# A two-layer perceiver on one core: routers joined to the self layers' ends, expert weights in two waits, a threshold search by four bits, a query evicted behind the key

## The chip, the cores and the metric

The program runs on one core of one Trainium2 chip, as one launch. The metric is the device time of a run in microseconds (us). A core has TensorE (matrix products, with weight loads of their own), VectorE, ScalarE and GpSimd (elementwise work), and SyncE, which here only starts transfers. Each works through its own queue in order, and semaphores order them against each other. Products go to PSUM, a small memory of eight banks of 2 KB per partition; everything else is read from and written to the on-chip SBUF of 128 partitions, or to device memory by DMA.

## The reference

The input x is 32 x 64 tokens of 256 numbers, the context 32 x 256 rows. Six steps add to x, each from its normalised value:

```python
x = x + _L0_xattn_ref(_layernorm(x, axis=-1), ctx_1024, ctx_1024, ...)        # 16 heads, 64 x 256 scores per batch
x = x + _L0_attn_ref(_layernorm(x, axis=-1), ...)                             # self attention, 64 tokens
x = x + _L0_ffn_ref(_layernorm(x, axis=-1), L0_ffn_auxfree_bias, L0_ffn_router_w, L0_ffn_w1, L0_ffn_w2)
x = x + _L1_xattn_ref(_layernorm(x, axis=-1), ctx_1024, ctx_1024, mask_1x1xSxS2_ff0, mask_BxS2_ik0, ...)
x = x + _L1_attn_ref(_layernorm(x, axis=-1), ...)                             # causal
x = x + _L1_ffn_ref(_layernorm(x, axis=-1), L1_ffn_Ws, L1_ffn_bs, L1_ffn_W1, ...)
```

The two expert layers route in different ways. In the first each token picks its experts, in the second each expert picks its tokens:

```python
# L0: every token takes its 2 best of 8 experts, hidden width 256
biased = logits + auxfree_bias
_, idx = jax.lax.top_k(biased, 2)
# L1: every expert takes its k = 2048 / 8 = 256 best tokens, hidden width 1024
route_prob = jax.nn.softmax(xf @ Ws + bs, axis=-1).T
route_vals, routes = jax.lax.top_k(route_prob, k)
```

## The kernel before

x stays in SBUF as NT = 16 tiles of 128 tokens (`m.x`). Each of the six steps is a set of functions, one per engine, that the engines run one after the other: `cross_*`, `self_*`, `router_*` and `mix0_*` for the first layer, then `cross_*` (now masked), `self_*`, `router_*` and `mix1_*`. The order on an engine is the order of the code; what holds an engine up is a `wait_ge` on a semaphore. Loops over tiles are partly unrolled and partly hardware loops (`Fori`).

**Cross layer.** `cross_scalar` evicts, for each tile of two batches (b, b + 1), key and query from PSUM and takes the exponentials bank by bank (`exps`). In the masked layer the order in a tile's second half is: exponentials of banks 0 and 1, key (L339), exponentials of bank 2, query (L332), exponentials of bank 3, then pT evictions (`second_turns`, L361). TensorE's `output` of the previous tile (L262) shares its bank with the query and waits for the query's eviction; the product (L248) waits for the pT evictions; VectorE's `context` (L472 to L476) waits for the product, and VectorE's `output` (L487) for TensorE's.

**Self layer's end and router.** `self_vector` ends with the context of the last tile, the statistics of tiles 14 and 15 and their outputs. `start_vector` normalises two router tiles there. `rstd_gpsimd` (L91) makes the reciprocal deviations of tiles 0 and 1, and, when the last moments are there, of tiles 2 to 15 in one instruction. `router_vector` then normalises tile by tile into four slots (`y_slot`: m.y and m.z, L101). A slot is free when TensorE has turned it and SyncE's store of it (`store_y`, L1378 and L1528) has landed. `router_tensor` turns a tile (L1047, two transposes), ScalarE evicts it into `m.yT_all` (L1089), and per group of four tiles TensorE multiplies the router's 128x8 weights with 512 tokens (L1057). The logits come out as 8 rows of tokens, ScalarE evicts them (L1093), and 16 transposes (L1079) put them into token rows for VectorE (L1119).

**First expert layer.** `mix0_*` runs 39 tiles of 128 gathered rows, in pairs. TensorE does `hidden` for two tiles (L1247), turns the gathered rows of the next pair (L1238) and does `out` for two tiles (L1256). VectorE's `weights` copies the tile's expert weights into a slot, w1 (L1324) and w2 (L1325), with one semaphore behind both, `weights_ready`, which `hidden` waits for. In `four` these copies stand behind the slot's output copy (L1333).

**Second expert layer.** After the softmax, `mix1_threshold_vector` finds for each expert the bit pattern of its 256th largest probability, from the top, two bits in a round: 15 rounds, each comparing 3 candidates x 16 tiles x 8 experts (L1444), summing over tiles (L1446), a TensorE count over the 128 partitions (L1589), and updates (L1449 to L1454, L1443). Then `mix1_slots_vector` gives every chosen token a slot, and for each expert an index pass (VectorE one-hots L1503, TensorE L1604) gives the list for GpSimd's gather (L1557). TensorE runs the index passes of experts 0, 1 and 2, then turns expert 0's rows (L1613) and starts its hidden (L1625).

## Time and profile before

| what | us |
|---|---|
| median of three runs | 1291.91 (1291.16 to 1296.08) |
| the profiled execution | 1291.98 |
| its span | 1289.5 |
| TensorE busy, share of the span | 1090.1 (85%) |
| VectorE | 817.3 (63%) |
| ScalarE | 703.7 (55%) |
| GpSimd | 437.7 (34%) |
| TensorE in 1100 to 1150 | 9.35 |

TensorE is busy for most of the span as its records count, but these overlap in part, and the share says little of a single stage. The stages stand in time as follows: first cross layer to about 310, first self layer to 458, router to 480, routing and first expert layer to 600, masked cross layer to about 915, causal self layer to 1068, router to 1091, search and slots to 1141, index passes and second expert layer to the end. A row of the timeline is: start, duration, engine, line, operation, out<-in, shapes, count; in brackets the idle time before it and what ended it. TensorE shows a float32 product as two records, and rows named PEld are its weight loads. PEclk is the granted clock of TensorE as a share of 2.4 GHz.

### The profile page before, as it was taken

The numbers are of one execution on the slowest core, as the hardware profiler recorded it, in microseconds if no ns is written. First come the engines' busy times: TensorE is split into PE (matmuls) and PEld (weight loads), VectorE is DVE, ScalarE is ACT, GpSimd is POOL, SyncE is SP. The second block draws the span as 40 slices with busy tenths as digits, with TensorE's granted clock in tenths as the row PEclk, the third lists the DMA queues.
The fourth block names the chain that finished last, engine by engine and source line by source line (L and its number), as shares of the span: only waits on it lengthen the run. The fifth ranks groups of instructions, "written<-read, shape, count | busy, mean of one in ns | idle before, by whom it ended". The sixth has DMA issues, their size and how long they took to land.

```text
span 1289.5 us, 35553 instructions
## 1 busy us (share of the span) xinstructions
PE 1090.1 (85%) x12292; PEld 893.9 (69%) x12292; DVE 817.3 (63%) x2765; ACT 703.7 (55%) x2799; POOL 437.7 (34%) x550
## 2 busy tenths in 40 slices
PE   6999999996699864997999999999689975059996
PEld 5878888885588723875777877788577762038885
DVE  4677767774377646443688888887478874773200
ACT  4766676663599822221666666766299982002231
POOL 1212121211766413443455454454233330012331
PEclk9999999998899996999799999999899998559998
DMA  6350101001000011333222222224000004003561
GB/s 206 122 195 24 33 24 33 26 17 34 2 2 1 2 67 44 111 114 90 67 67 63 76 71 75 58 81 155 2 2 2 0 2 133 0 26 113 175 192 20
DMA packets 49720, 81.41 MB, mean 63 GB/s; under 512 B 7504, under 2 KB 39536, under 8 KB 46704
## 3 DMA queue, kind: packets, MB, share of 16 engines
q1 hardware_dynamic: 43168, 66.87, 15.5%
q0 software_dynamic: 6480, 13.57, 4.5%
q8 instruction: 46, 0.75, 0.2%
q14 instruction: 26, 0.21, 0.1%
HBM read 66.79 MB, written 13.63 MB: 62 GB/s over the span
## 4 chain that ended last, share of the span: by engine, by line
PE 43%; DVE 19%; ACT 15%; issue 15%; POOL 5%; DMA 1%; DVEq 1%; POOLq 0%; SPq 0%; ACTq 0%
ACT sb_probs L353 7%; ACT sb_probs L823 6%; PE aux L1625 5%; PE scores L1636 4%; PE scores L235 4%; PE aux L207 4%; PE aux L1247 3%; PE aux L248 3%; PE aux L200 3%; PE scores L221 3%; PE aux L262 3%; DVE sb_probs L447 2%; PE scores L1256 1%; POOL sb_qbd L989 1%; PE scores L699 1%
## 5 line engine op out<-in xcount | busy, mean ns | idle before, releaser
L353 ACT ACTIVATE sb_probs<-sb_probs,sb_neg_max 128x256 f32<-128x256 f32 x256 | 127.0, 500 | 92.4 <-DVE sb_neg_max L453 92.4
L353 ACT ACTIVATE sb_probs<-scores,sb_neg_max 128x256 f32<-128x256 f32 x256 | 118.1, 485 | 57.8 <-DVE sb_neg_max L438 57.8
L572 POOL TENSOR_TENSOR sb_inv_rows<-sb_inv_sum,sb_shapes 128x256 f32<-128x256 f32 x64 | 39.5, 616 | 294.0 <-DVE sb_inv_sum L481 294.0
L235 PE MATMUL scores<-sb_shapes,sb_probs 128*128 128x128 f32 x1024 | 132.2, 276 | 7.5 <-ACT sb_probs L353 7.2
L235 PEld LDWEIGHTS scores<-sb_shapes,sb_probs 128*128 128x128 f32 x1024 | 114.5, 141 | 25.4 <-ACT sb_probs L353 16.0
L207 PE MATMUL aux<-sb_proj,sb_ctx_slots 128*128 128x256 f32 x512 | 131.5, 380 | 0.0
L200 PE MATMUL aux<-sb_ctx_slots,sb_proj 128*128 128x256 f32 x512 | 127.5, 393 | 0.4 <-DMA sb_ctx_slots<-in_ctxT 0.4
L200 PEld LDWEIGHTS aux<-sb_ctx_slots,sb_proj 128*128 128x128 f32 x512 | 94.6, 194 | 21.6 <-issue 10.9
L464 DVE COPY sb_pT<-scores 128x512 f32<-128x512 f32 x128 | 82.2, 683 | 35.1 <-PE scores L235 35.1
L207 PEld LDWEIGHTS aux<-sb_proj,sb_ctx_slots 128*128 128x128 f32 x512 | 92.5, 191 | 10.4 <-issue 0.7
L447 DVE CUSTOM_DVE_ANT_0 sb_probs<-scores,sb_add_mask 128x256 f32<-128x256 f32 x256 | 93.9, 421 | 0.0
L823 ACT ACTIVATE sb_probs<-sb_shifted,sb_neg_tile_max 128x64 f32<-128x64 f32 x256 | 85.1, 333 | 2.4 <-DVE sb_neg_tile_max L880 1.8
L438 DVE TENSOR_REDUCE sb_neg_max<-scores 128x2 f32<-128x512 f32 x128 | 79.5, 683 | 10.5 <-PE scores L221 10.5
L673 PE MATMUL aux<-sb_yT,sb_proj 128*128 128x128 f32 x512 | 70.3, 294 | 15.5 <-DVE sb_V L896 10.3
L221 PE MATMUL scores<-sb_K,sb_qbd 32*128 32x256 f32 x1024 | 78.5, 409 | 5.2 <-ACT sb_K L339 2.6
L673 PEld LDWEIGHTS aux<-sb_yT,sb_proj 128*128 128x128 f32 x512 | 64.4, 205 | 22.3 <-DVE sb_V L896 11.1
L361 ACT ACTIVATE sb_pT<-scores 128x512 f32<-128x512 f32 x128 | 72.3, 596 | 13.5 <-PE scores L235 13.3
L996 POOL TENSOR_TENSOR sb_inv_rows<-sb_tile_inv,sb_shapes 128x512 f32<-128x512 f32 x32 | 33.6, 1049 | 125.5 <-DVE sb_tile_inv L885 125.5
L248 PE MATMUL aux<-sb_pT,sb_V 128*32 128x128 f32 x2048 | 70.4, 276 | 6.4 <-issue 5.7
L823 ACT ACTIVATE sb_probs<-scores,sb_neg_tile_max 128x64 f32<-128x64 f32 x256 | 75.8, 356 | 0.0
L1678 ACT ACTIVATE sb_yT_all<-aux,sb_cols 128x256 f32<-128x256 f32 x64 | 30.3, 474 | 80.1 <-PE aux L1625 80.1
L248 PEld LDWEIGHTS aux<-sb_pT,sb_V 128*32 128x32 f32 x2048 | 51.7, 110 | 28.8 <-issue 26.6
(228 smaller groups left out, 2513.7 us busy)
## 6 DMA issues: line engine op xcount, KB each, us to landing
sb_ctx_slots<-in_ctxT SPq DMA_DIRECT2D x64, 256.0 KB, 3.4
sb_w<-in_mix_w SPq DMA_DIRECT2D x16, 1024.0 KB, 6.9
sb_keep_drop<-mask_rows SPq DMA_DIRECT2D x32, 256.0 KB, 3.6
o_rows<-sb_pT SPq DMA_DIRECT2D x39, 128.0 KB, 1.9
sb_w<-in_mix_w SPq DMA_DIRECT2D x2, 2048.0 KB, 7.7
sb_proj<-in_proj SPq DMA_DIRECT2D x3, 1024.0 KB, 6.3
y_rows<-sb_y SPq DMA_DIRECT2D x16, 128.0 KB, 1.7
y_rows<-sb_z SPq DMA_DIRECT2D x16, 128.0 KB, 1.7
```

Of the source, the lines that this page charges most:

```text
L200: last = nc.tensor.matmul(m.ring[0][:, g * S2:(g + 1) * S2], L.wk[:, d, g * P:(g + 1) * P], m.ctxT[:, slot, d, :], start=d == 0, stop=d == ...
L207: last = nc.tensor.matmul(m.ring[1][:, k * D:(k + 1) * D], m.ctxT[:, slot, d, k * P:(k + 1) * P], L.wv[:, d, :], start=d == 0, stop=d == D ...
L221: last = nc.tensor.matmul(m.scores[:, j * 512 + g * S2:j * 512 + (g + 1) * S2], m.qbd[rows, 0, c, g, :], m.K[rows, c, g, :], start=True, s ...
L235: last = nc.tensor.transpose(m.scores[:, r * 512 + n * P:r * 512 + (n + 1) * P], m.probs[:, c, 2 * r + j, k * P:(k + 1) * P], m.ident[:, :])
L248: nc.tensor.matmul(m.context[32 * j:32 * j + 32, g * P:(g + 1) * P], m.V[:, c, k, 32 * p:32 * p + 32], m.pT[:, p // 2, p % 2, k, :], start ...
L353: last = nc.scalar.activation(m.probs[:, c, p, :], source, ACT.Exp, bias=m.neg_max[:, c, 2 * j + g:2 * j + g + 1], accum_out=m.row_sum[:, ...
L361: nc.scalar.activation(m.pT[:, r, :, :, :], m.scores[:, r * 512:(r + 1) * 512], ACT.Identity).then_inc(s.pT_second_ready, 1)
L438: nc.vector.tensor_reduce(m.neg_max[:, c, 2 * j:2 * j + 2], bank, AX_X, ALU.max, negate=True).then_inc(s.max_ready, 1)
L447: nc.vector.tensor_tensor_reduce(out=m.probs[:, c, g * PG + j, :], in0=m.scores[:, j * 512 + g * S2:j * 512 + (g + 1) * S2], in1=m.add_mas ...
L464: nc.vector.tensor_copy(m.pT[:, r, :, :, :], m.scores[:, r * 512:(r + 1) * 512]).then_inc(s.pT_first_ready, 1)
L673: last = nc.tensor.matmul(m.bank[QK][:, at + g * P:at + (g + 1) * P], weight[:, d, g * P:(g + 1) * P], m.yT[:, odd, d, :], start=d == 0, s ...
L823: last = nc.scalar.activation(m.probs[:, odd, p, c * S:(c + 1) * S], source, ACT.Exp, bias=m.neg_tile_max[:, odd, k:k + 1], accum_out=m.ti ...
```

## The change

Six edits. (1) The router's start moves into the self layer's functions: GpSimd makes the reciprocal deviations in four steps (tiles 0 to 11 before the last tile's scale, then 12 and 13, 14, 15), VectorE normalises tiles 0, 1 and 2 around the last context, TensorE turns tiles 0 and 1 before the last output. (2) The router turns tiles into four PSUM banks, and the logits of each tile are made at once with the turned tile as the stationary operand and the 128x8 router weights streamed, so that tokens are rows; the group passes, the ScalarE evictions of logits and the 16 small transposes go. (3) w1 and w2 of an expert tile have a semaphore each; w1 is copied when `hidden` of the same slot is done, and tile 1's rows are turned behind hidden 0. (4) The search takes four bits in a round: each partition holds one of 16 guesses for one of 8 experts, the probabilities of all 2048 tokens are spread over the partitions by copies and 16 transposes, and each of 8 rounds compares and counts 2048 columns in one instruction (L1441). (5) The third index pass moves into expert 0's hidden. (6) In the masked cross layer the query is evicted right behind the key. The Gelu table of the last layer is loaded before its first use.

```diff
@@ cross_scalar, tile
         if not last and L.masked:
             key(b + 2, 0)
+            query(t + 1)
         exps(b + 1, 1, range(2, 3))
-        if not last:
+        if not last and not L.masked:
             query(t + 1)
@@ self_tensor
     tile(NT, 0, "end")
+    for t in range(2):
+        router_turn(nc, pe, m, following, router, t)
     pe.wait_ge(s.x_done, NT - 1)
     output(NT - 1)
@@ self_vector
-    start_vector(nc, dve, m, following)
+    router_norm(nc, dve, m, following, 0)
+    router_norm(nc, dve, m, following, 1)
     context(NT - 1)
+    router_norm(nc, dve, m, following, 2)
     stats(NT - 2)
@@ self_gpsimd
     tile(NT - 2, 0, "last but one")
+    router_rstd(nc, pool, m, following, 0)
     tile(NT - 1, 1, "last")
@@ router
+STEPS = (0, 12, 14, 15, NT)
...
+def router_turn(nc, pe, m, L, s, t):
+
+    pe.wait_ge(m.norm.y_ready, L.ys + t + 1)
+    if t >= 4:
+        pe.wait_ge(s.yT_ready, L.round * NT + t - 3)
+    at = t % 4 * 512
+    for d in range(DC):
+        last = nc.tensor.transpose(m.scores[:, at + d * P:at + (d + 1) * P], y_slot(m, t % 4)[:, d * P:(d + 1) * P],
+                                   m.ident[:, :])
+    last.then_inc(s.yT_in_psum, 1)
...
         for d in range(DC):
-            last = nc.tensor.matmul(m.ring[2][0:E8, :], L.router[:, d, :], yT[:, :, d, :],
+            last = nc.tensor.matmul(m.bank[0][:, t * E8:(t + 1) * E8], yT[:, d, :], L.router[:, d, :],
                                     start=d == 0, stop=d == DC - 1)
...
+    for t in range(2, 4):
+        router_turn(nc, pe, m, L, s, t)
     for t in range(NT):
+        last = logits(t)
+        if t + 4 < NT:
+            router_turn(nc, pe, m, L, s, t + 4)
     last.then_inc(s.logits_in_psum, 1)
...
+    for t in range(3, NT):
+        if t >= 4:
+            dve.wait_ge(s.yT_in_psum, L.round * NT + t - 3)
+            dve.wait_ge(L.stored[t % 4], t // 4 * 16)
+        router_norm(nc, dve, m, L, t)
@@ mix0_vector
     def four(i, e, first=False):
-        for slot in range(4):
-            out(i + slot, slot, first)
-            weights(slot % 2, e[slot])
+        for half in (0, 2):
+            for odd in range(2):
+                dve.wait_ge(s.h_in_psum, i + half + odd + 1)
+                first_weights(odd, e[half + odd])
+            for odd in range(2):
+                out(i + half + odd, half + odd, first)
+                second_weights(odd, e[half + odd])
@@ mix1_threshold_vector
+    for quarter in (0, 2):
+        v.tensor_copy(*probs_copies(m, quarter)).then_inc(s.copies_by_vector, 1)
+    dve.wait_ge(s.spread_in_psum, 1)
+    for r, low in enumerate(SEARCH_BITS):
+        cand = m.step_bits[:, 0:1] if r == 0 else m.cand[:, :]
+        link(v.tensor_scalar(m.hit, m.scores[:, :], cand.bitcast(F32), None, ALU.is_ge, ALU.add,
+                             accum_out=m.count[:, :]))
+        v.tensor_scalar(m.enough[:, :], m.count[:, :], CAP - 0.5, None, ALU.is_ge).then_inc(s.compare_ready, 1)
+        if r > 0:
+            link(v.tensor_tensor(m.level[:, :], m.level[:, :], m.gain[:, :], ALU.bitwise_or))
+        dve.wait_ge(s.count_in_psum, r + 1)
+        step, each = 2.0 ** low, GUESSES // (1 << SEARCH_WIDTH[r])
+        link(v.tensor_scalar(m.gain[:, :], m.ring[0][:, 0:1], step / each, -step, ALU.mult, ALU.add))
+        if r < len(SEARCH_BITS) - 1:
+            link(v.scalar_tensor_tensor(m.cand[:, :], m.gain[:, :], m.level[:, :], m.step_bits[:, r + 1:r + 2],
+                                        ALU.bitwise_or, ALU.bitwise_or))
@@ mix1_tensor
         for f in range(FC1):
+            if first and f == FC1 // 2:
+                index(2)
...
     index(1)
-    index(2)
     transpose_rows(0, 0)
```

TensorE, end of the first self layer and router, before: L721, L730 are the last product, L738 an output, L1047 a turn of a normalised tile (sb_y, sb_z are the slots), L1057 the group passes, L1079 the small transposes (the loop over groups stands between):

```order
L730 MATMUL aux<-sb_pT,sb_V 32x128 x16
L738 MATMUL aux<-sb_proj,sb_contextT 128x256 x2
L1047 MATMUL aux<-sb_shapes,sb_y 128x128 x4
L1047 MATMUL aux<-sb_shapes,sb_z 128x128 x4
L1047 MATMUL aux<-sb_shapes,sb_y 128x128 x4
L1057 MATMUL aux<-sb_yT_all,sb_router0 8x512 x2
...
L1057 MATMUL aux<-sb_yT_all,sb_router0 8x512 x2
L1079 MATMUL aux<-sb_shapes,sb_probs 128x8 x16
```

The same place in the changed kernel; L739 is the output, L1063 a turn, L1073 the logits of a tile:

```order
L731 MATMUL aux<-sb_pT,sb_V 32x128 x16
L1063 MATMUL scores<-sb_shapes,sb_y 128x128 x4
L739 MATMUL aux<-sb_proj,sb_contextT 128x256 x2
L1063 MATMUL scores<-sb_shapes,sb_z 128x128 x4
L1073 MATMUL aux<-sb_router0,sb_yT_all 128x8 x2
...
L1063 MATMUL scores<-sb_shapes,sb_z 128x128 x2
L1073 MATMUL aux<-sb_router0,sb_yT_all 128x8 x8
```

Two turns moved ahead of the last output, and a pair of small logits products stands behind each turn instead of one wide pair behind four.

ScalarE, second half of a tile of the masked cross layer, before: L353 are the exponentials, L339 the key, L332 the query, L361 the pT evictions:

```order
L353 ACTIVATE sb_probs,sb_row_sum<-sb_probs,sb_neg_max 128x256 x4
L339 ACTIVATE sb_K<-aux,sb_cols 128x256 x2
L353 ACTIVATE sb_probs,sb_row_sum<-sb_probs,sb_neg_max 128x256 x2
L332 ACTIVATE sb_q<-aux,sb_cols 128x128 x2
L353 ACTIVATE sb_probs,sb_row_sum<-sb_probs,sb_neg_max 128x256 x2
L361 ACTIVATE sb_pT<-scores 128x512 x2
```

And now:

```order
L353 ACTIVATE sb_probs,sb_row_sum<-sb_probs,sb_neg_max 128x256 x4
L339 ACTIVATE sb_K<-aux,sb_cols 128x256 x2
L332 ACTIVATE sb_q<-aux,sb_cols 128x128 x2
L353 ACTIVATE sb_probs,sb_row_sum<-sb_probs,sb_neg_max 128x256 x4
L361 ACTIVATE sb_pT<-scores 128x512 x2
```

The query moved ahead of one bank's exponentials; nothing is added.

## Rows read from the trace of the kernel before

**Rows 1.** The page's first line: the span.

```profile
span 1289.5 us, 35553 instructions
```

**Rows 2.** Windows of 2 us: stretch, busy time of each engine, PEclk, DMA.

```profile
458.00:460.00 2.00, 1.03 (x6) 0.48 (x4) 1.18 (x6) 0.77 (x2) 0.20 (x1) 1.00 0.00 0
...
462.00:464.00 2.00, 0.88 (x5) 0.55 (x6) 1.47 (x4) 0.64 (x2) 0.37 (x1) 0.90 0.05 17
```

**Rows 3.** Timeline of the routers, all engines and SyncE's queue, and the page's DMA issues.

```profile
445.25 1.05 POOL L996 TENSOR_TENSOR sb_inv_rows<-sb_tile_inv,sb_shapes 128x512 f32<-128x512 f32 x1 [5.03 <-DVE sb_tile_inv L885]
...
459.80 2.58 POOL L91 TENSOR_TENSOR sb_rstd<-sb_moments,sb_minus_half 128x14 f32<-128x14 f32 x1 [4.92 <-DVE sb_moments L79]
...
468.04 0.93 SPq L1378 DMA_DIRECT2D y_rows<-sb_y  x2
...
470.94 0.93 SPq L1378 DMA_DIRECT2D y_rows<-sb_y  x2
...
476.38 1.88 PE L1057 MATMUL aux<-sb_yT_all,sb_router 128*8 128x512 f32 x4 [0.72 <-ACT sb_yT_all L1089]
...
478.94 1.06 PEld L1079 LDWEIGHTS aux<-sb_shapes,sb_probs 8*128 8x128 f32 x16 [1.60 <-ACT sb_probs L1093]
...
480.12 0.29 DVE L1119 TENSOR_TENSOR sb_logits<-aux,sb_zero_bias 128x128 f32<-128x128 f32 x1 [7.24 <-PE aux L1079]
...
1081.92 0.42 PEld L1047 LDWEIGHTS aux<-sb_shapes,sb_z 128*128 128x128 f32 x4 [0.86 <-issue]
...
y_rows<-sb_y SPq DMA_DIRECT2D x16, 128.0 KB, 1.7
```

**Rows 4.** Timeline of the search: probabilities, one round's restart, first marks.

```profile
1092.52 0.29 DVE L1426 TENSOR_TENSOR sb_combine<-sb_combine,sb_route_col 128x128 f32<-128x128 f32 x1
...
1094.95 0.18 DVE L1449 SCALAR_TENSOR_TENSOR sb_gain<-aux,sb_bits 128x24 f32<-128x24 f32 x1 [0.30 <-PE aux L1589]
...
1134.03 0.49 DVE L1468 TENSOR_TENSOR sb_marks<-sb_combine,sb_threshold 128x128 bf16<-128x128 f32 x2 [0.21 <-DVE sb_threshold L1454]
```

**Rows 5.** Timeline, self layer's end and second router: prices near new operations.

```profile
455.66 0.48 DVE L904 TENSOR_SCALAR sb_halves<-aux,sb_shapes 128x256 f32<-128x256 f32 x1
...
1074.12 1.09 PE L1047 MATMUL aux<-sb_shapes,sb_y 128*128 128x128 f32 x4
```

**Rows 6.** Timeline of the first expert layer, TensorE's hidden and a slow weight copy.

```profile
539.26 2.03 PEld L1247 LDWEIGHTS aux<-sb_yT,sb_probs 128*128 128x128 f32 x16 [0.72 <-DVE sb_probs L1325]
539.27 2.22 PE L1247 MATMUL aux<-sb_yT,sb_probs 128*128 128x128 f32 x16 [0.32 <-DVE sb_probs L1325]
...
586.31 0.94 DVE L1325 COPY sb_probs<-sb_w 128x512 f32 x1
```

**Rows 7.** Timeline of a tile of the masked cross layer, second half.

```profile
778.94 0.60 ACT L332 ACTIVATE sb_q<-aux,sb_cols 128x128 f32<-128x128 f32 x2
...
779.60 1.13 PE L262 MATMUL aux<-sb_proj,sb_contextT 128*128 128x256 f32 x4 [0.75 <-ACT sb_q L332]
...
780.42 1.06 ACT L361 ACTIVATE sb_pT<-scores 128x512 f32<-128x512 f32 x2
...
781.52 1.08 PE L248 MATMUL aux<-sb_pT,sb_V 128*32 128x128 f32 x32
...
783.05 0.35 DVE L472 TENSOR_SCALAR sb_halves<-aux,sb_shapes 128x128 f32<-128x128 f32 x1
```

**Rows 8.** Second expert layer's start: timeline, and DMA issues of 1060 to 1180.

```profile
1146.64 0.95 POOL L1557 DMA_INDIRECT sb_ctx_slots<-y_rows,sb_index  x1 [0.30 <-issue]
...
1153.33 1.09 PE L1613 MATMUL aux<-sb_shapes,sb_ctx_slots 128*128 128x128 f32 x4
...
1155.20 9.48 PE L1625 MATMUL aux<-sb_yT_all,sb_w 128*128 128x256 f32 x32 [0.78 <-ACT sb_yT_all L1669]
...
1164.52 0.94 PE L1604 MATMUL scores<-sb_token,sb_probs 128*128 128x2 bf16 x32
...
sb_ctx_slots<-y_rows,sb_index POOLq DMA_INDIRECT x6, 2.8
```

More of the change, by code:

```diff
@@ L1583, in mix1_tensor @@
     weights_loaded = [s.weights_loaded0, s.weights_loaded1]
-    with pe.Fori(0, SEARCH_LOOPS) as i:
-        for k in range(SEARCH_STEPS):
-            pe.wait_ge(s.compare_ready, i * SEARCH_STEPS + k + 1)
-            nc.tensor.matmul(m.ring[0][:, 0:3 * E8], m.ones[:, :], m.hits[:, :], start=True,
-                             stop=True).then_inc(s.count_in_psum, 1)
+    for t in range(NT):
+        if t % (NT // 4) == 0:
+            pe.wait_ge(s.copies_by_scalar if t // (NT // 4) % 2 else s.copies_by_vector, t // (NT // 2) + 1)
+        last = nc.tensor.transpose(m.scores[:, t * P:(t + 1) * P], m.copies[:, t * P:(t + 1) * P], m.ident[:, :])
+    last.then_inc(s.spread_in_psum, 1)
+    for r in range(len(SEARCH_BITS)):
+        pe.wait_ge(s.compare_ready, r + 1)
+        nc.tensor.matmul(m.ring[0][:, 0:1], m.same_expert[:, :], m.enough[:, :], start=True,
+                         stop=True).then_inc(s.count_in_psum, 1)
+    pe.wait_ge(s.level_ready, 1)
+    nc.tensor.transpose(m.ring[1][:, 0:P], bc(m.level[:, :].bitcast(F32), [P, P]), m.ident[:, :]).then_inc(s.level_in_psum, 1)
     pe.wait_ge(s.marks_ready, 2)
```

193 lines of the change are left out of this document (74 added, 119 removed).

## The prediction

> **What bounds the kernel now.** I read first the granted clock and the busy shares, then the chain of waits, then the timeline at the six places that the diff touches. One core runs a chain of stages, and the span is 1289.5 us [rows 1]. The profiled execution took 1291.98 us, 0.07 us from the median of 1291.91 us, so the sum below is taken from 1291.98 us. No engine is the bound everywhere. In the cross and self layers TensorE, VectorE and ScalarE hand work to each other, in the second expert layer TensorE is dense, and between them lie serial stretches in which one short chain is all there is. The reader is to see three of these. Between the last moments of a self layer (459.80) and its logits (480.12) lie 20.3 us [rows 3]. Between the probabilities and the first marks (1092.81 to 1134.03) lie 41.2 us in which VectorE makes 15 rounds and TensorE is asked for one short count in each [rows 4]. And VectorE's index passes keep the first dense matmul of the second expert layer until 1155.20 [rows 8]. What is saved there comes off the end whole, since the stages before and after do not overlap with them. In the first expert layer TensorE waits 0.32 us before each pair of tiles [rows 6], and in the masked cross layer TensorE waits for an eviction [rows 7].
>
> **Routers, two of them.** Three things go. First the wait for the reciprocal deviations of 14 tiles, 2.58 us on GpSimd, in which nothing else moves [rows 3]; twelve tiles are now done earlier, behind GpSimd's spread of the last tile, where it stood idle for 5.03 us [rows 3], and its 12 columns take less than that 2.58 us, so I cost it at nothing (without the gap the last scale, and so the last product, would come up to 2.3 us later). Second the end: last 8x512 pass, eviction, 16 small transposes, 3.7 us from 476.38 to 480.12 [rows 3]. Third the grouping by four. The three normalisations and two turns put into the self layer's end lie where VectorE and TensorE wait for the last product and output. In the new loop a tile needs a free y buffer, that is, its store landed. SyncE issues four stores in 2.90 us (468.04 to 470.94) and they land after 1.7 us [rows 3]. Tile 3 is normalised at 459.8 and stored at 460.2; tile 15 needs store 11, eight stores later: 460.2 + 5.8 + 1.7 = 467.7, some 0.4 us more for the normalisation, 0.3 us late issues, and turn, eviction and four tiles' logits 1.8 us: 470.2. That would save 9.9 us. TensorE's own work is the other limit. It has 13 turns of 0.21 us (four loads in 0.42 us, a turn has two) and 64 passes (16 tiles, two halves, each recorded twice) whose price the trace doesn't show: 128 columns loaded, 8 streamed. The nearest row is the 16 small transposes, 1.06 us of loads, 0.066 us each [rows 3]; the other end is the experts' load, 2.03 us for 16, 0.127 us each [rows 6]. So 6.9 or 10.8 us, against the 10.4 us of the stores. With the first the stores bound and the router saves 9.9 us; with the second TensorE does, and with two late evictions about 9.0 us are saved. I take 9.0 us each, 18.0 us in all: the second router is the same code.
>
> The rows show that a load of 128 columns costs at least 0.066 us however little is streamed behind it. The Trainium skill's page "TensorE: Matmul & The Clock Gate", section "Step-by-step: what each phase is for", says that the loading time goes with the number of columns loaded; by that rule this edit works against itself, since before eight columns were loaded for 512 streamed, and now 128 for eight. Taken alone it would make the passes dearer (4.2 to 8.1 us against the 1.88 us per group before), and the gain would have to come from the waits alone; the sum above holds it already.
>
> **Expert weights, first layer.** Before, both halves of a tile's weights are copied behind its slot's output copy, and hidden waits for both. Now the first half is copied once the same slot's hidden is done, while TensorE is still at the pair's turns and outs, and the second half is awaited only by out, a pair's hidden later. TensorE's 0.32 us goes at 19 handovers [rows 6]: 6.1 us. The one copy that took 0.94 us at 586.31 [rows 6], with 1.0 us of extra idle behind it, is then hidden too. The new waits queue VectorE's output copies behind hidden's end, which is over by then; GpSimd's gathers and SyncE's stores keep two pairs of distance. The first pair turns tile 1 behind hidden 0, which costs an eviction of 0.4 us between them: 6.1 + 1.0 - 0.7 = 6.4 us, from 4 to 7.
>
> **Query evicted behind the key, 15 tiles.** The two query evictions end at 779.54, output starts at 779.60 [rows 7]; put before the third bank's exponentials they end about 1.0 us earlier, and TensorE, idle for 0.75 us before 779.60, starts output that much earlier. But ScalarE's total until its pT evictions is unchanged: they end at 780.42 + 1.06 = 781.48 in either order, and the product's second half waits for them. It could start at 781.5 instead of about 782.0, so VectorE's context, at 783.05 [rows 7], comes 0.5 us earlier, not 0.75. VectorE has work up to there. I take 15 x 0.5 = 7.5 us; ends 0 (another engine ends last anyway) and 11 (0.75 each).
>
> **Search.** New: two copies of 512 elements 0.7 us, beside two on ScalarE; 16 transposes, at 1.2 GHz 0.27 us each (four in 1.09 us) [rows 5], since TensorE has been idle: 4.3 us (at 2.4 GHz some 1.8 us). Then eight rounds. The compare over 2048 columns from PSUM is not in the trace; the same operation from PSUM takes 0.35 us for 128 and 0.48 us for 256 [rows 5, 7], 0.13 us per 128, so 0.48 + 14 x 0.13 = 2.30 us, plus 0.1 us for the sum's read-out. Then 0.18 for the flag, 0.30 from its end through TensorE's count to VectorE's next start [rows 4], and two small ones of 0.18 with 0.03 behind each. 3.30 us a round, 26.4 us; the last transpose and copy 0.9 us. In sum 32.3 us for 41.2 us: 8.9 us saved. A double rate in the compare would give 8 us more, transposes at 2.4 GHz 2.5 us more, an accumulator read of 0.3 us 1.6 us less: 7 to 17. I take 8.9, since all rows from PSUM run at the slow rate. The Trainium skill's "VectorE: DVE Perf Modes", section "Mode 2×_2P — use both read ports for one tensor", says that PSUM has one read port and so no doubled mode; from its clock of 0.96 GHz the estimate is 2.13 us plus the fixed part, and by it the round would be within 0.1 us of mine.
>
> **Third index pass.** Expert 0's rows are gathered at 1146.64 and land 2.8 us later; index 2 keeps TensorE until 1153.33 [rows 8]. Moved into the hidden, the turn starts at about 1149.6, 3.7 us earlier, and the pass costs TensorE 0.94 us in between, as the later one does [rows 8]: 2.8 us saved (1.5 to 3.7). The Gelu table, loaded early now, hid behind a cold matmul before: nothing.
>
> **Sum**: 18.0 + 6.4 + 7.5 + 8.9 + 2.8 = 43.6 us; 1291.98 - 43.6 = 1248.4 us, rounded to 1248 us. Its own range, from the ends above, is 1240 to 1254.
>
> **Rivals.**
> A. TensorE falls to 1.2 GHz in the new router loops. For it: the clock was granted in full in 458 to 460 with TensorE busy for half, and fell in 462 to 464 [rows 2], behind the 2.58 us in which only GpSimd worked [rows 3]. Against it: the new loop has no such stretch. But its TensorE streams little between its loads, and no row shows how the clock takes that. A router wholly at 1.2 GHz needs 26 transposes x 0.27 + 64 x 0.13 = 15.4 us, saving 4.6 instead of 9.0: 1248.4 + 8.8 = 1257 us. With the dearer load it would be 23 us and no gain: 1272 us.
> B. The query's move gives nothing, because exponentials or VectorE end last there: 1256 us.
> C. The search's parts are cheaper (compare or transposes): 1240 us.
> D. Slower than before: the compare over four PSUM banks with a running sum costs far more per element. At four times the rate it is 8.4 us, 8 x 6.1 = 49 us more: 1297 us. It decides from 7.8 us per compare on. No row shows such a rate, the nearest ones speak against it.
>
> **How the numbers follow.** Forecast 0.50; A 0.22; B 0.14; C 0.10; D 0.02; mixtures of A with B, up to 1272 us, 0.02. The range 1240 to 1262 takes in the forecast, B, most of A and the upper half of C, about 0.9 less what the unknown costs spread: 0.8. A measurement can tell 0.5% (6.5 us). Faster by more has 0.97, within 0.01, slower 0.02.
>
> **What would show it.** Logits 10 to 12 us after the last moments, twice; granted clock 1.00 there (A: 0.50 and turns of 0.5 us). Pairs of experts 0.3 us shorter, without the wait ahead of hidden. Tiles of the masked layer 0.5 us shorter, with output's wait for the query gone. Compares of 2.3 to 2.5 us, eight of them, and marks 32 us after the probabilities. The first dense matmul 3.7 us earlier against its index passes. Wrong would be: a wait of TensorE for y stores over 1 us per tile, product waiting as long as before, or the clock at half through both routers.

## The result and the profile after

The changed kernel takes **1256.55 us** (median of 4 runs, 1254.27 to 1260.53), the kernel before beside it 1293.99 us; the ratio is 0.971, with a 95% interval of 0.969 to 0.974. The profiled execution took 1256.47 us with a span of 1254.6 us, against 1291.98 and 1289.5 us. So 35.5 us went, of which 34.9 us are in the span. The forecast was 1248 us, in a range of 1240 to 1262 us: the sign and the range were right, and of the sum's 43.6 us 8.1 us didn't come (8.7 us in the span).

Both spans can be cut at the same events, read from the timelines: the last moments of a self layer, the start of VectorE's addition that makes the logits, the last output copy of the first expert layer, and the last exponential of the masked cross layer. All are in us.

| stretch | before | after | change | forecast |
|---|---|---|---|---|
| start to last moments of self layer 1 | 459.56 | 463.92 | +4.36 | 0 |
| to logits 1 | 20.56 | 18.41 | -2.15 | -9.0 |
| to last output copy of expert layer 1 | 119.20 | 105.38 | -13.82 | -6.4 |
| to last exponential of the masked cross layer | 310.26 | 301.69 | -8.57 | -7.5 |
| to last moments of self layer 2 | 159.97 | 160.63 | +0.66 | 0 |
| to logits 2 | 21.04 | 17.53 | -3.51 | -9.0 |
| to the end | 198.91 | 187.04 | -11.87 | -11.7 |

Query and search came about as forecast, and the expert weights gave twice their term. The routers gave 5.7 us instead of 18.0, and 4.4 us were lost in the first self layer and 0.7 us in the second, where nothing had been expected.

**Routers.** The granted clock in windows of 2 us of the changed kernel (stretch, busy time and instructions of PE, PEld, DVE, ACT, POOL, then PEclk, DMA share, GB/s), against [rows 2]:

```profile
460.00:462.00 2.00, 0.87 (x6) 0.63 (x6) 1.90 (x6) 0.66 (x2) 0.00 (x0) 1.00 0.28 94
462.00:464.00 2.00, 0.95 (x6) 0.59 (x4) 1.60 (x11) 0.38 (x1) 0.55 (x1) 1.00 0.30 102
464.00:466.00 2.00, 1.54 (x9) 1.54 (x10) 1.37 (x5) 0.38 (x1) 0.65 (x1) 0.67 0.08 27
466.00:468.00 2.00, 2.00 (x12) 2.00 (x12) 0.58 (x2) 0.77 (x2) 0.00 (x0) 0.50 0.52 174
...
480.00:482.00 2.00, 2.00 (x11) 2.00 (x11) 0.00 (x0) 0.00 (x0) 0.00 (x0) 0.50 0.00 0
```

In the two windows ahead of the loop TensorE is busy for less than half. Its clock falls at 464.7, just behind the start of the last turn ahead of the loop (464.46). From 466 on it is busy through every window, and its clock stays at half, 1.2 GHz, to the end. One tile on its timeline (start, us, engine, line, operation, out<-in, count, idle before):

```profile
466.47 0.48 PEld L1063 LDWEIGHTS scores<-sb_shapes,sb_y 128*128 128x128 f32 x2
466.68 0.67 PE L1063 MATMUL scores<-sb_shapes,sb_y 128*128 128x128 f32 x2
466.93 0.98 PEld L1073 LDWEIGHTS aux<-sb_router,sb_yT_all 128*128 128x128 f32 x4
467.14 0.86 PE L1073 MATMUL aux<-sb_router,sb_yT_all 128*128 128x8 f32 x4
467.16 0.41 DVE L1047 TENSOR_SCALAR sb_z<-sb_x,sb_moments,sb_rstd 128x256 f32<-128x256 f32 x1 [1.79 <-PE scores L1063]
...
467.64 0.48 PEld L1063 LDWEIGHTS scores<-sb_shapes,sb_z 128*128 128x128 f32 x2
```

A tile takes 467.64 - 466.47 = 1.17 us: 0.46 for the turn's loads, 0.71 for the logits' four. VectorE waits here for TensorE's turn (1.79 us), not for a store; over both routers its waits in this line are 8.9 us for TensorE and 1.7 us for stores. So TensorE is the bound, at the lower clock.

**First expert layer**, against [rows 6]; the first line is TensorE's load of a pair's hidden, the second its two outs, the third the next pair's load:

```profile
537.53 1.97 PEld L1230 LDWEIGHTS aux<-sb_yT,sb_probs 128*128 128x128 f32 x16
...
539.97 1.89 PE L1240 MATMUL scores<-sb_probs,sb_hT 128*128 128x256 f32 x8
...
541.48 1.97 PEld L1230 LDWEIGHTS aux<-sb_yT,sb_probs 128*128 128x128 f32 x16
```

Neither load waits any more, and the second one starts 0.38 us before the outs end (539.97 + 1.89 = 541.86). A pair takes 541.48 - 537.53 = 3.95 us. Before it was 4.71 us, from the load at 539.26 to the next pair's at 543.97.

**Masked cross layer**, against [rows 7]:

```profile
761.75 0.35 ACT L332 ACTIVATE sb_q<-aux,sb_cols 128x128 f32<-128x128 f32 x1
...
762.24 1.05 PE L262 MATMUL aux<-sb_proj,sb_contextT 128*128 128x256 f32 x4
...
763.97 1.07 ACT L361 ACTIVATE sb_pT<-scores 128x512 f32<-128x512 f32 x2
...
765.09 0.65 PE L248 MATMUL aux<-sb_pT,sb_V 128*32 128x128 f32 x16 [0.36 <-ACT sb_pT L361]
...
766.02 0.35 DVE L473 TENSOR_SCALAR sb_halves<-aux,sb_shapes 128x128 f32<-128x128 f32 x1 [0.25 <-PE aux L255]
```

Output no longer waits, and the product's second half waits for ScalarE's eviction, which ends at 765.04, and context follows it by 0.98 us instead of 783.05 - 781.48 = 1.57: 0.59 us a tile.

**Search and second expert layer's start**, against [rows 4, 5, 8]:

```profile
1070.29 3.68 PE L1589 MATMUL scores<-sb_shapes,sb_probs 128*128 128x128 f32 x16 [2.77 <-DVE sb_probs L1437]
...
1074.00 2.35 DVE L1441 TENSOR_SCALAR_CACHE_REDUCE sb_probs<-scores,sb_shapes 128x2048 bf16<-128x2048 f32 x1 [3.44 <-PE scores L1589]
1076.28 0.08 DVE L1441 DVE_READ_ACCUMULATOR sb_probs<-scores,sb_shapes 128x1 f32 x1
...
1076.84 0.16 DVE L1448 TENSOR_SCALAR sb_gain<-aux 128x1 int32<-128x1 f32 x1 [0.28 <-PE aux L1593]
...
1077.28 2.35 DVE L1441 TENSOR_SCALAR_CACHE_REDUCE sb_probs<-scores,sb_cand 128x2048 bf16<-128x2048 f32 x1
...
1101.43 0.49 DVE L1468 TENSOR_TENSOR sb_marks<-sb_combine,sb_threshold 128x128 bf16<-128x128 f32 x2
...
1112.69 1.04 POOL L1557 DMA_INDIRECT sb_ctx_slots<-y_rows,sb_index  x1 [61.77 <-DVE sb_index L1508]
...
1118.80 5.98 PE L1633 MATMUL aux<-sb_yT_all,sb_w 128*128 128x256 f32 x16 [0.78 <-ACT sb_yT_all L1680]
```

A compare takes 2.35 us and 0.08 for the read-out, a round some 3.3 us, and the marks come 31.7 us after the probabilities (1069.77) instead of 41.2.

### The profile page after: what moved, and what is told of

Same layout as the page of the kernel before. It is cut to its first block, busy times and chain, and to the rows that moved or that the text cites. A ratio compares the mean times of both kernels' runs of the same rounds, so it can differ in the third digit from the quotient of the medians.

```text
span 1254.6 us, 35356 instructions
## 1 busy us (share of the span) xinstructions
PE 1095.2 (87%) x12366; PEld 923.6 (74%) x12366; DVE 815.4 (65%) x2708; ACT 702.2 (56%) x2794; POOL 439.9 (35%) x554
## 4 chain that ended last, share of the span: by engine, by line
PE 45%; ACT 17%; DVE 17%; issue 15%; POOL 5%; DMA 1%; DVEq 1%; POOLq 0%; ACTq 0%
ACT sb_probs L353 8%; ACT sb_probs L826 6%; PE aux L1633 5%; PE scores L1644 4%; PE scores L235 4%; PE aux L248 3%; PE aux L207 3%; PE aux L1230 3%; PE aux L200 3%; PE scores L1240 3%; PE scores L221 3%; DVE sb_probs L448 2%; PE aux L1073 2%; PE scores L700 2%; DVE sb_probs L1441 2%
## 5 line engine op out<-in xcount | busy, mean ns | idle before, releaser
L353 ACT ACTIVATE sb_probs<-sb_probs,sb_neg_max 128x256 f32<-128x256 f32 x256 | 126.8, 501 | 84.1 <-DVE sb_neg_max L454 84.1
L353 ACT ACTIVATE sb_probs<-scores,sb_neg_max 128x256 f32<-128x256 f32 x256 | 118.0, 485 | 58.0 <-DVE sb_neg_max L439 57.9
L248 PE MATMUL aux<-sb_pT,sb_V 128*32 128x128 f32 x2048 | 73.2, 277 | 10.9 <-issue 5.7
L361 ACT ACTIVATE sb_pT<-scores 128x512 f32<-128x512 f32 x128 | 72.1, 596 | 13.7 <-PE scores L235 13.7
L1001 POOL TENSOR_TENSOR sb_inv_rows<-sb_tile_inv,sb_shapes 128x512 f32<-128x512 f32 x32 | 33.6, 1050 | 124.9 <-DVE sb_tile_inv L888 124.9
```

What stands on the lines that cost most here:

```text
L248: nc.tensor.matmul(m.context[32 * j:32 * j + 32, g * P:(g + 1) * P], m.V[:, c, k, 32 * p:32 * p + 32], m.pT[:, p // 2, p % 2, k, :], start ...
L353: last = nc.scalar.activation(m.probs[:, c, p, :], source, ACT.Exp, bias=m.neg_max[:, c, 2 * j + g:2 * j + g + 1], accum_out=m.row_sum[:, ...
L361: nc.scalar.activation(m.pT[:, r, :, :, :], m.scores[:, r * 512:(r + 1) * 512], ACT.Identity).then_inc(s.pT_second_ready, 1)
```

## The experiments

The theory is that each part does its own work and they add up; the routers run at 1.2 GHz, and the first self layer's 4.4 us are no work of the change. The rivals are that the early reciprocal deviations hold the layer's end up, that the expert layer's unexpected gain comes from elsewhere, and that the router loop is limited by its loads at any clock.

The stretches of all profiled executions, cut as above; the last column is the median with the ratio to the kernel before beside it (whose median was 1291.5 to 1295.9 us); the stretch of self layer 2, 160 to 162 us in all, is left out. Rows with a + are the changed kernel with unread matmuls added, "groups" is the changed kernel with the logits in groups of four again:

| kernel | to moments 1 | router 1 | expert 1 | masked cross | router 2 | to the end | median, ratio |
|---|---|---|---|---|---|---|---|
| before | 459.56 | 20.56 | 119.20 | 310.26 | 21.04 | 198.91 | |
| weights alone | 464.13 | 20.58 | 105.96 | 309.48 | 21.11 | 198.80 | 1281.7, 0.990 |
| semaphores alone | 459.75 | 20.51 | 114.68 | 309.41 | 21.14 | 199.03 | 1291.5, 0.997 |
| query alone | 459.59 | 20.47 | 119.11 | 302.98 | 21.18 | 199.03 | 1286.7, 0.995 |
| routers alone | 458.46 | 18.56 | 120.17 | 309.09 | 17.45 | 199.36 | 1290.8, 0.998 |
| search, index alone | 463.24 | 20.61 | 119.26 | 309.64 | 21.13 | 186.60 | 1283.2, 0.992 |
| after | 463.92 | 18.41 | 105.38 | 301.69 | 17.53 | 187.04 | 1256.6, 0.971 |
| + start | 459.85 | 17.41 | 106.70 | 302.66 | 17.41 | 187.11 | 1251.8, 0.967 |
| + ahead | 464.37 | 16.52 | 106.34 | 302.30 | 14.77 | 187.28 | 1249.1, 0.965 |
| + in the loop | 459.19 | 23.27 | 106.38 | 302.15 | 22.23 | 186.70 | 1263.9, 0.977 |
| + ahead, in the loop | 463.24 | 12.65 | 106.53 | 302.42 | 12.65 | 185.88 | 1246.7, 0.963 |
| + ahead, two in the loop | 464.54 | 15.90 | 106.70 | 302.30 | 15.90 | 186.06 | 1250.4, 0.965 |
| groups | 464.57 | 16.00 | 106.58 | 302.44 | 14.75 | 186.65 | 1253.4, 0.967 |
| all three | 460.94 | 14.00 | 106.32 | 302.14 | 13.91 | 187.04 | 1246.1, 0.963 |

Medians have to be read with care: one kernel's times lie in two groups some 5 us apart. Of 17 runs of the kernel before beside the search, 5 took 1290.4 to 1291.4 us and 12 took 1295.8 to 1297.8 us. Over all the 43 runs of it beside the experiments, the 19 that took 1290.4 to 1292.6 us have a mean granted clock of 0.932 to 0.935, the 24 that took 1295.4 to 1297.9 us one of 0.925 to 0.932. So a part of a few us is read from its stretch, not from the median.

**Expert weights alone** (b_weights).

```
-        pe.wait_ge(s.weights_ready, i + 1)
+        pe.wait_ge(s.w1_ready, i + 1)
...
+        pe.wait_ge(s.w2_ready, i + 1)
...
+                dve.wait_ge(s.h_in_psum, i + half + odd + 1)
+                first_weights(odd, e[half + odd])
```

> The kernel before with the expert weights' edit alone: a semaphore for each half, the copies in the new order, tile 1 turned behind the first hidden. The prediction priced it at 6.4 us by TensorE's 0.32 us of idle time ahead of each pair: about 1286 us, pairs at 4.71 - 0.32 = 4.4 us. The theory after the traces is that the price is the idle time of the weight loads, 0.72 us in the same row, since before no load of the next hidden could run under the last passes of out: 19 x 0.72 = 13.7 us, about 1279 us, pairs at 3.95 to 4.0 us. If instead the gain of 14 us in the changed kernel came from another part or another clock, the pairs here stay at 4.4 us.

Measured: 1281.7 us (ratio 0.990, 0.987 to 0.993), with the layer's stretch 13.2 us shorter. TensorE's loads of two pairs:

```profile
540.49 1.97 PEld L1247 LDWEIGHTS aux<-sb_yT,sb_probs 128*128 128x128 f32 x16
...
544.44 1.97 PEld L1247 LDWEIGHTS aux<-sb_yT,sb_probs 128*128 128x128 f32 x16
```

A pair takes 3.95 us, so the edit alone does it, and the price is the 0.72 us of PEld and not the 0.32 us of PE in [rows 6]: 4.71 - 3.95 = 0.76 us. The time is above the 1279 us expected, with the late first self layer. The first output copy comes 1.9 us later after the logits (31.6 for 29.8 us, the turn behind hidden 0 among it), the pairs' output copies span 15.1 us less: 13.7 for the handovers, the rest for the slow copy's stall. This kernel does nothing new before 480 us and yet has the first self layer of the changed kernel, 464.13.

**Semaphores without the new order** (b_semaphores): both copies stay behind the slot's output copy, and tile 1 is turned behind hidden 0 here too.

```
         for slot in range(4):
             out(i + slot, slot, first)
-            weights(slot % 2, e[slot])
+            first_weights(slot % 2, e[slot])
+            second_weights(slot % 2, e[slot])
```

> The kernel before with a semaphore for each half of the expert weights, but both copies still behind the slot's output copy, in the old order. It splits the 13.2 us that the edit alone saved between the two semaphores and the order of the copies. Before, the next hidden's loads waited 0.72 us, and a copy takes 0.42: hidden is released one copy earlier, so 0.3 us of the wait stay, pairs of 4.71 - 0.42 = 4.3 us and 19 x 0.42 = 8 us saved, 1283 us by the early course of the first self layer and 1288 by the late. If the order alone brings the gain, pairs stay at 4.7 us; if the semaphores alone do, they are at 3.95 us.

```profile
543.22 2.04 PEld L1247 LDWEIGHTS aux<-sb_yT,sb_probs 128*128 128x128 f32 x16 [0.39 <-DVE sb_probs L1325]
...
547.60 2.03 PEld L1247 LDWEIGHTS aux<-sb_yT,sb_probs 128*128 128x128 f32 x16 [0.39 <-DVE sb_probs L1325]
```

Pairs take 4.38 us, and the median is 1291.5 us (ratio 0.997): the semaphores take 0.33 us off the wait, which is one copy's pitch on VectorE (543.09 - 542.75 = 0.34 in this timeline), and the order of the copies the other 0.39. Expected were 0.42 and 8 us; the stretch is 4.5 us shorter, since the first pair's start costs 1.8 us here too.

**Query alone** (b_query).

```
             key(b + 2, 0)
+            query(t + 1)
         exps(b + 1, 1, range(2, 3))
-        if not last:
+        if not last and not L.masked:
```

> The kernel before with the query's move alone. The prediction has 15 x 0.5 = 7.5 us: about 1285 us. Its rival B has nothing: 1292 us, with the two tiles of the masked layer as long as before (about 37.5 us by the eviction starts). The traces of the two kernels show 8.4 us between the masked layer's start and end, about 1284 us.

Measured: the masked cross layer is 7.3 us shorter, the median 1286.7 us (ratio 0.995, 0.993 to 0.997). Of 10 runs 5 took 1284.1 to 1284.7 us and 5 took 1288.7 to 1290.1. The profiled one, 1284.52 us, is 7.5 us below the profiled kernel before, with the same first self layer. The forecast stands, rival B falls.

**Routers alone** (b_router): the self layers' ends, the loop and the counts of the norms as in the changed kernel.

> The kernel before with the routers' edit alone. The prediction has 18.0 us: 1274 us. Theory after the traces: the loop runs at 1.2 GHz and its loads cost 0.24 us each, so a router saves only 2 to 3.5 us, and the first self layer's 4.4 us later end is no work of the edit but the clock, which fell at another moment there. That gives 1286 to 1289 us, with the first self layer's last output between 454 and 459. The rival: the reciprocal deviations of 12 tiles, now computed beside the layer, hold its end up; then the last output is at 458 or later, behind a scale that waits for GpSimd, and the kernel is at 1289 us or above.

Measured: 18.56 and 17.45 us, so 2.0 and 3.6 us saved, the same as in the changed kernel. The last moments of the first self layer are at 458.46, 1.1 us earlier than before, with the reciprocal deviations of 12 tiles beside the layer. So that step doesn't hold this layer up: the rival falls. (The second self layer took 161.8 us here for 160.0 before, but 161.7 in b_semaphores, which doesn't touch it.) The median is 1290.8 us, above the 1286 to 1289 us expected, and the ratio is 0.998 (0.996 to 1.000), since with 10 runs in both groups the median shows 0.7 us of the 5.3 us by which the profiled executions differ.

**Search and third index pass alone** (b_search).

> The kernel before with the search by four bits and the third index pass behind the first hidden, nothing else. The prediction has 8.9 + 2.8 = 11.7 us: 1280 us. The traces of the two kernels show 9.4 + 2.7 = 12.1 us. If the three other parts and this one add up, their sum is the changed kernel's whole gain where the first self layer takes the same course; if the gain here is under 9 us, a part of the changed kernel's gain is one that the parts only have together.

Measured: 12.3 us less from the logits to the end, 1283.2 us, once more with the late first self layer (463.24). The four parts' own stretches sum to 13.2 + 7.3 + 5.6 + 12.3 = 38.4 us; the changed kernel's, without the self layers, to 39.9. They add up. The span shortened by 34.9 us, and the other 5.0 are the two self layers, 4.4 and 0.7.

**Work ahead of the router loops** (a_ahead). On the changed kernel; nobody reads what it writes.

```
+def keep_busy(nc, pe, m, bank, times):
+    for _ in range(times):
+        nc.tensor.matmul(m.bank[bank][:, :].rearrange("p (n k) -> p n k", k=P), m.earlier[:, :],
+                         bc(m.ones[:, None, :], [P, 4, P]), start=True, stop=True)
...
+    keep_busy(nc, pe, m, QK, 4)
     pe.wait_ge(s.x_done, NT - 1)
...
+    router_turn(nc, pe, m, L, s, 2)
+    keep_busy(nc, pe, m, TURN0, 7)
+    router_turn(nc, pe, m, L, s, 3)
```

> The changed kernel with 11 matmuls of 512 bfloat16 columns whose results nobody reads, where TensorE waits ahead of each router loop: 4 behind the first two turns, 7 between turns 2 and 3. It tells whether the idle stretch ahead of the loop is what lowers the clock. If it is, the granted clock stays 1.00 into the loop, a tile takes about 0.7 us instead of 1.17, and each router ends about 5 us earlier: 1246 us. If the loop itself, which loads 128 columns to stream eight, lets the clock fall, it is at 0.50 some microseconds later than now and the gain is 0 to 3 us each: 1251 to 1257 us. If the added matmuls only delay turn 3, it is 1 us slower.

```profile
466.00:468.00 2.00, 1.68 (x16) 1.59 (x17) 0.41 (x1) 1.15 (x3) 0.00 (x0) 1.00 0.43 144
468.00:470.00 2.00, 1.92 (x13) 1.83 (x14) 1.24 (x3) 0.77 (x2) 0.00 (x0) 0.63 0.56 188
470.00:472.00 2.00, 2.00 (x12) 2.00 (x12) 0.82 (x2) 0.57 (x2) 0.00 (x0) 0.50 0.58 197
...
1052.00:1054.00 2.00, 2.00 (x21) 2.00 (x20) 0.69 (x2) 1.30 (x4) 0.00 (x0) 1.00 0.54 184
1054.00:1056.00 2.00, 1.96 (x18) 1.87 (x17) 1.38 (x4) 0.99 (x3) 0.00 (x0) 0.90 0.56 190
```

The clock now stays at 1.00 for the loop's first microseconds and then falls inside it. In the first router (upper lines) TensorE had waited 0.32 us for VectorE shortly before; in the second (lower lines) it was idle for 0.04 us between 1050 and the fall at 1055.6. So the idle stretch isn't the only cause: the loop itself lets the clock fall. At the full clock a tile takes 0.62 us (turns at 465.56 and 466.17). Saved against the changed kernel are 1.9 and 2.8 us, and the median is 1249.1 us: the first branch of the expectation fell, the second holds by the clock and by what each router gained, though the median is 2 us below its range.

**And one matmul in the loop** (a_ahead_loop).

```
         last = logits(t)
+        if t < NT - 1:
+            keep_busy(nc, pe, m, TURN0, 1)
```

> The kernel with matmuls ahead of the router loops, and one matmul more of 512 bfloat16 columns behind each tile's logits. With those ahead alone the granted clock stayed 1.00 up to 468 and then fell to 0.50 in a loop in which TensorE was busy all the time. If what the loop lacks is columns streamed behind its loads, one matmul of 512 may hold the clock: a tile at 2.4 GHz 0.58 + 0.21 = 0.8 us instead of 1.17, each router 3 to 4 us shorter than with the work ahead alone, about 1242 us. If it isn't enough, a tile takes 1.17 + 0.43 = 1.6 us and each router is 5 us longer, about 1259 us.

```profile
466.00:468.00 2.00, 2.00 (x19) 1.78 (x19) 1.07 (x3) 1.00 (x3) 0.00 (x0) 1.00 0.58 197
...
474.00:476.00 2.00, 1.86 (x17) 1.68 (x16) 0.10 (x1) 0.20 (x1) 0.00 (x0) 1.00 0.24 76
```

```profile
465.22 0.38 PE L662 MATMUL aux<-sb_ones,sb_earlier 128*128 128x512 bf16 x1
465.44 0.38 PE L1071 MATMUL scores<-sb_shapes,sb_y 128*128 128x128 f32 x2
465.65 0.51 PE L1081 MATMUL aux<-sb_router,sb_yT_all 128*128 128x8 f32 x4
466.02 0.38 PE L662 MATMUL aux<-sb_ones,sb_earlier 128*128 128x512 bf16 x1
```

The clock holds, and with added work a tile takes 0.80 us instead of 1.17: 0.22 for the added matmul, 0.21 for the turn, 0.37 for the logits, half of the 0.71 us at 1.2 GHz. Both routers take 12.65 us. Against the work ahead alone the routers are 3.9 and 2.1 us shorter (3 to 4 expected). The kernel is at 1246.7 us (0.963 of before, 0.960 to 0.966), faster than both kernels, where 1242 us were expected; its first self layer is the late one.

**In the loop alone** (a_loop): the same without the work ahead.

> The changed kernel with the one matmul of 512 bfloat16 columns behind each tile's logits, and nothing ahead of the loops. If the idle stretch ahead lowers the clock and the loop without wide streams only keeps it from coming back, the loop with them starts at 0.50 and recovers within some tiles: each router 14 to 15 us from its last moments, 1249 us. If work ahead isn't needed at all, each router takes 12.7 us as with both, 1246 us. If the clock doesn't come back, a tile takes 1.6 us and it is at 1260 us or above.

```profile
458.00:460.00 2.00, 0.49 (x5) 0.27 (x3) 1.84 (x9) 0.38 (x1) 1.04 (x2) 0.99 0.19 66
460.00:462.00 2.00, 2.00 (x12) 1.80 (x11) 0.64 (x2) 0.58 (x2) 0.08 (x1) 0.50 0.21 70
...
480.00:482.00 2.00, 2.00 (x11) 1.82 (x11) 0.00 (x0) 0.00 (x0) 0.00 (x0) 0.50 0.00 0
```

My main expectation fell. The clock falls behind the idle stretch, at 460.0, 0.2 us behind the start of the last turn ahead of the loop, and in the second router at 1053.9, 1.4 us behind it. The same loop that holds the clock in the kernel above neither keeps it here nor brings it back. The routers take 23.3 and 22.2 us, longer than in any other kernel, at 1263.9 us. So two things together make the term: the wait ahead, behind which the clock falls, and a loop that can't raise it. What in the added matmul holds the clock was not separated: its 512 columns, its type, or only that there is more of such work beside turns and narrow passes.

**Two matmuls in the loop** (a_ahead_loop2).

> The same with two such matmuls behind each tile's logits. If the clock holds, a tile takes 0.58 + 0.42 = 1.0 us: each router some 1.5 us shorter than with the work ahead alone, about 1246 us, and dearer than with one if one is enough. If it falls all the same, a tile takes 2.0 us: each router 11 us longer, above 1265 us.

Measured: the clock holds, 15.90 us each, 1250.4 us. Expected were some 1.5 us less than with the work ahead alone and 1246 us; it is 0.6 us less in the first router and 1.1 us more in the second. The second matmul costs 15 x 0.22 = 3.3 us a router and brings nothing.

**Groups behind the new start** (a_groups): the logits as before, router weights loaded, four tiles streamed.

```
+            last = nc.tensor.matmul(m.bank[GROUP_BANK[g]][0:E8, :], L.router[:, d, :], yT[:, :, d, :],
+                                    start=d == 0, stop=d == DC - 1)
...
+        last = nc.tensor.transpose(m.bank[0][:, t * E8:(t + 1) * E8], m.logitsT[0:E8, t * P:(t + 1) * P],
+                                   m.ident[0:E8, 0:E8])
```

> The changed kernel's early start, with the logits of the kernel before: four tiles to a group, the eight columns of router weights loaded and 512 columns streamed, 16 small transposes at the end. It tells the load price and its clock from the rest. Theory: a tile's logits as rows cost four loads, 0.98 us at the clock that they bring about; in groups TensorE has 13 turns of 0.21 and four passes of 1.88 us, the clock comes back as it did before in 466 to 470, and logits end 14 to 16 us after the last moments instead of 18.4 and 17.5: 1249 to 1252 us. If the serial end of 3.7 us and the turns cost as much as the loads do, it is 1256 us. The prediction, in which the grouping was what cost, would have it at 1260 us or above.

```profile
466.47 2.97 PE L1079 MATMUL aux<-sb_yT_all,sb_router 128*8 128x512 f32 x4
...
470.65 1.88 PE L1079 MATMUL aux<-sb_yT_all,sb_router 128*8 128x512 f32 x4 [0.18 <-ACT sb_yT_all L1099]
```

The first group's passes take 2.97 us at the lower clock; behind them the clock is back, at 1.00 in 470 to 472, and the next ones take 1.88 us. Routers take 16.0 and 14.8 us, less than the logits as rows in the changed kernel, in spite of the serial end. So at the clock that they get, logits as rows cost more than the groups do. The kernel is at 1253.4 us, 1.4 us above the range expected, and below the changed kernel's 1256.6. Read against before, the early start, with its four banks, shortens the routers by 4.6 and 6.3 us, and making the logits as rows gives 2.4 and 2.8 us of it back. Groups with matmuls ahead were not run.

**Start of the first self layer** (a_start): 40 such matmuls, only in that layer.

```
     value(0, 0)
+    if L.normed:
+        for _ in range(40):
+            nc.tensor.matmul(m.scores[:, 0:4 * P].rearrange("p (n k) -> p n k", k=P), m.earlier[:, :],
+                             bc(m.ones[:, None, :], [P, 4, P]), start=True, stop=True)
     pe.wait_ge(s.v_ready, n + 1)
```

> The changed kernel with 40 matmuls of 512 bfloat16 columns in the 9.8 us in which TensorE waits at the start of the first self layer, results unread. The traces so far come with two courses of that layer: the granted clock falls a second time at 342 (the changed kernel, and the kernel before with the expert weights alone) or doesn't (before), and the last moments come 4.6 us later or not. If the idle stretch at 321 to 330 sets this off, the clock is 1.00 all through, the first passes behind the wait take 2.0 instead of 3.8 us, the layer ends at the early moment less 1 to 2 us, and the time is 5 to 6 us below the changed kernel's: 1250 us, with a smaller spread. If not, it is 1256 us.

Windows of 342 to 346: first the kernel before, then the changed kernel, then this one:

```profile
342.00:344.00 2.00, 2.00 (x17) 1.67 (x14) 1.94 (x3) 1.53 (x7) 1.92 (x5) 1.00 0.00 0
344.00:346.00 2.00, 1.99 (x71) 1.60 (x71) 0.91 (x2) 2.00 (x16) 1.84 (x3) 1.00 0.03 8
```

```profile
342.00:344.00 2.00, 2.00 (x34) 1.88 (x31) 0.43 (x1) 0.54 (x3) 2.00 (x3) 0.50 0.03 8
344.00:346.00 2.00, 2.00 (x10) 2.00 (x9) 0.94 (x3) 1.32 (x5) 1.84 (x4) 0.50 0.00 0
```

```profile
342.00:344.00 2.00, 1.99 (x23) 1.57 (x24) 1.83 (x4) 1.80 (x9) 1.92 (x4) 1.00 0.00 0
344.00:346.00 2.00, 2.00 (x72) 1.71 (x68) 1.06 (x3) 2.00 (x16) 1.84 (x3) 1.00 0.00 0
```

In the changed kernel the clock falls a second time, here it doesn't, and the last moments are at 459.85: 4.1 us earlier, 1251.8 us. All four runs (1250.95 to 1253.83) are below the changed kernel's lowest, 1254.27. But the early course also comes without these matmuls, in a_loop (459.19) and four other traces, so one trace with them, and a second in a_all, speak for the idle stretch as the cause and don't show it. The further 1 to 2 us didn't come, since at the layer's end, from 444 to 448, the clock fell here too, as it did before.

**All three** (a_all): the start's 40, those ahead, one in the loop.

> The changed kernel with all three: the matmuls at the start of the first self layer, those ahead of the router loops, and one behind each tile's logits. The first alone gave 4.7 us, the two others together 9.8 us below the changed kernel. Theory: they act in different stretches and add up: 1256.5 - 14.5 = 1242 us, with the last moments of the first self layer at 459 to 460, both routers 12.7 us. If one clock hangs on the other, or if the layer's course is chance whatever stands at its start, it is 1246 us.

Measured: 1246.1 us, from 1241.4 to 1254.1, so no gain over a_ahead_loop that six runs can tell: the 1242 us fell as the median. The last moments are at 460.94, with no second fall at 342. The routers take 14.0 and 13.9 us here, with the clock at 1.00 to their ends; in the first one a store is late:

```profile
463.06 2.39 SPq L1386 DMA_DIRECT2D y_rows<-sb_y  x2
...
466.34 0.41 DVE L1059 TENSOR_SCALAR sb_y<-sb_x,sb_moments,sb_rstd 128x256 f32<-128x256 f32 x1 [1.93 <-DMA y_rows<-sb_y]
...
466.81 0.20 PEld L1075 LDWEIGHTS scores<-sb_shapes,sb_y 128*128 128x128 f32 x2 [1.42 <-DVE sb_y L1059]
```

Once TensorE keeps its pace, the four y buffers and their stores are next; what made this store late was not looked into.

## Why the prediction was right and wrong

**Routers, 18.0 us forecast, 5.7 came.** The step that failed is the clock at which the loop's loads and passes were priced. The prediction took TensorE's work at the full clock, with the stores as the other limit, and gave the lower clock 0.22 as rival A, since the new loop "has no such stretch" of idle time. There is one ahead of the loop: TensorE was busy for 0.87 and 0.95 us of two windows of 2 us, and in the loop the clock didn't come back. The runs show both halves (a_ahead, a_loop) and, with both mended, 7.9 and 8.4 us saved per router. At the full clock a tile took 0.62 us in a_ahead, so 16 tiles are an estimated 9.9 us, against the 20.3 - 9.0 = 11.3 us that the prediction gave a router and the 10.4 us of its stores: the 9.0 us were no bad figure for the clock that they assumed, though no run has a whole router at that clock without added work. A pass costs, with its load, 0.37 / 4 = 0.09 us at 2.4 GHz, between the two rows taken for it (0.066 and 0.127), and 0.71 / 4 = 0.18 us at 1.2 GHz. Rival A took 0.13 us for the passes; with the measured prices its sum is 26 x 0.23 + 64 x 0.18 = 17.5 us instead of 15.4, and the routers took 18.4 and 17.5 us.

The prediction's comparison of the logits, "4.2 to 8.1 us against the 1.88 us per group before", sets 16 tiles against one group of four; four groups are 7.5 us. At 2.4 GHz the logits as rows are 16 x 0.37 = 5.9 us, an estimate from a_ahead_loop, and so not dearer. At 1.2 GHz they are 16 x 0.71 = 11.4 us, and the groups win because their clock comes back. The Trainium skill's "TensorE: Matmul & The Clock Gate", section "Step-by-step: what each phase is for", says that a load's time goes with its columns. The traces agree in direction only, with 0.09 us for a load of eight columns (a_groups) and 0.52 / 4 = 0.13 us for one of 128 (a_ahead_loop), both at 2.4 GHz.

**The range held in part by luck.** 1257 us was A's number, but not by A's terms. The routers missed 12.3 us of their forecast (A said 8.8) and the self layers lost 5.0 us; the expert weights gave 7.4 us, query and search 1.2 us more than forecast. Without that surplus the time would have been some 1265 us, outside the range.

**Expert weights, 6.4 us forecast, 13.8 came (13.2 alone).** The mis-sized term is the handover. The rows gave two idle times for the handover, 0.72 us of PEld and 0.32 us of PE [rows 6], and the sum took PE's. Before, the next pair's loads couldn't run under the last streams of out; with the wait gone they do, and then the whole 0.72 us goes: 19 x 0.72 = 13.7 us. The 0.32 us are what the wait still lasted when the streams had ended, the other 0.4 us the loads that now run under them. That loads are pulled ahead of matmuls in flight is stated by the Trainium skill, "TensorE: Matmul & The Clock Gate", section "Step-by-step: what each phase is for"; the trace agrees, with hidden's loads starting at 541.48 while out's matmuls run until 541.86. The semaphores bring 0.33 of the 0.72, the order 0.39 (b_semaphores). The start of the first pair was under-priced too: the first output copy came 1.9 us later in b_weights, for 0.7 us forecast.

**Query, 7.5 us forecast, 8.6 came (7.3 alone).** This was right, and for its reason: pT's evictions keep their place, and context comes 0.59 us earlier (0.5 forecast).

**Search and third index pass, 11.7 us forecast, 11.9 came (12.3 alone).** A compare took 2.35 us (2.30 forecast from rows of 128 and 256 columns), its read-out 0.08 (0.1), a round 3.3 us as forecast, and the transposes 3.7 us for 4.3. The dense matmul of the second expert layer starts 1118.80 - 1112.69 = 6.1 us behind the first gather's issue, where it was 1155.20 - 1145.3 = 9.9.

**First self layer, 0 forecast, 4.4 us lost.** This was in no case. It isn't the edit: the weights alone and the search alone, which change nothing there, have it (464.13, 463.24), and the routers alone don't (458.46). It is a second fall of the clock at about 342. It is in seven of the twelve traces without added matmuls at the layer's start (moments at 463.2 to 464.6) and not in the other five (458.5 to 459.8), nor in the two with them. In the seven the clock had come back from its first fall later: in the window 334 to 336 it was 0.58 to 0.94 there, and 1.00 in the five. What decides between the two courses stays open. That the two groups of times are these two courses fits the mean granted clocks of the kernel before, higher in its faster group; the stretches of the unprofiled runs are not on record.

## What to carry to other kernels

Put a price on a new loop of TensorE at both clocks, and look at what the engine does ahead of it: a loop of loads with eight columns streamed each, entered behind waits, ran at 1.2 GHz though it was busy throughout, and unread matmuls ahead of it and in it were worth 9.8 us. Where a wait of TensorE is removed, look at the idle time of its weight loads too: here the gain was that, and not the idle time of its matmuls. A difference of some 5 us in a kernel of 1290 us is to be read from the stretch that was edited, and from single parts, before it is given a cause.
